# The attention loops of a gated cross-attention block, written out as a straight program

### Which function is being tuned?

```python
def _L0_xattn_ref(query, key, value, adj, mask, Wq, bq, Wk, bk, Wv, bv, Wo, bo):
    ...
    Q = heads(query, Wq, bq)
    K = heads(key, Wk, bk)
    V = heads(value, Wv, bv)
    scores = jnp.einsum('bhqd,bhkd->bhqk', Q, K) / jnp.sqrt(jnp.float32(D))
    scores = scores + adj[None, None, :, :]
    scores = jnp.where(mask == 0, jnp.float32(-jnp.inf), scores)
    weights = jax.nn.softmax(scores, axis=-1)
    out = jnp.einsum('bhqk,bhkd->bhqd', weights, V)
    ...
x = x + jnp.tanh(g_xattn[0]) * _L0_xattn_ref(_layernorm(x, axis=-1), ctx_1024, ctx_1024, ...)
x = x + jnp.tanh(g_ffn[0]) * _L0_ffn_ref(_layernorm(x, axis=-1), ...)
return x
```

### What does the change do?

The three computing engines run all 8 x 64 units as written-out code, with p and r as constants; SyncE and GpSimd run their batches as written-out code. With constant targets, `held_wait` no longer issues its extra increment. The order of the units and of the instructions on each engine, the buffers, and the semaphores' values are the same.

```diff
         def run(eng, step):
 
-            for r in range(LEAD):
-                step(0, r)
-            with eng.Fori(0, NPAIR - 1) as i:
-                for v in range(LEAD, LEAD + PAIR):
-                    step(i + v // PAIR, v % PAIR)
-            for r in range(LEAD, PAIR):
-                step(NPAIR - 1, r)
+            for p in range(NPAIR):
+                for r in range(PAIR):
+                    step(p, r)
...
             batch(0, True)
-            batch(1, False)
-            with sp.Fori(2, B) as b:
+            for b in range(1, B):
                 batch(b, False)
...
             batch(0, True)
-            with pool.Fori(1, B) as b:
+            for b in range(1, B):
                 batch(b, False)
```

### What does the profiler show before the change?

How to read it: one execution, slowest core, us unless ns; L and a number is a source line. 1 busy time by engine, 2 the same in 40 slices (tenths; PEclk the granted TensorE clock), 3 DMA queues, 4 the chain that set the end, 5 groups by cost and what they waited for, 6 DMA issues and landing times. The chain is left out here.

```text
span 1947.9 us, 36359 instructions
## 1 busy us (share of the span) xinstructions
PE 1799.3 (92%) x12280; PEld 1288.7 (66%) x12280; DVE 1516.5 (78%) x2524; ACT 1243.5 (64%) x2154; POOL 537.0 (28%) x476
## 2 busy tenths in 40 slices
PE   8999999999999999989999899994898898998995
PEld 6888876776766767767767677773654653754742
DVE  6455448998988989979989799993767857857757
ACT  3222228998978989979889799993543443443542
POOL 3324222110481102731106611002333123223111
PEclk9999998999999999989999999997999999999997
DMA  7766675331563222743306633106320320320101
GB/s 268 266 226 249 241 243 97 77 75 38 147 170 74 62 64 73 203 78 85 78 24 189 140 78 71 48 11 161 96 71 17 101 85 2 100 86 0 58 1 43
DMA packets 122034, 204.22 MB, mean 105 GB/s; under 512 B 11600, under 2 KB 64080, under 8 KB 121872
## 3 DMA queue, kind: packets, MB, share of 16 engines
q1 hardware_dynamic: 78640, 122.58, 18.9%
q0 software_dynamic: 42128, 77.36, 17.9%
q10 hardware_dynamic: 1104, 2.10, 0.3%
HBM read 143.01 MB, written 58.98 MB: 104 GB/s over the span
## 5 line engine op out<-in xcount | busy, mean ns | idle before, releaser
L759 DVE CUSTOM_DVE_ANT_0 a_neg<-a_sc_ps,am 128x1024 f32<-128x1024 f32 x512 | 622.8, 1217 | 18.7 <-ACT a_prob L708 14.6
L708 ACT ACTIVATE a_prob<-a_neg,a_row_min 128x1024 f32<-128x1024 f32 x512 | 586.5, 1145 | 32.6 <-DVE a_row_min L759 17.1
L624 PE MATMUL a_tr_ps<-a_ident,a_prob 128*128 128x128 f32 x4096 | 553.0, 279 | 36.0 <-ACT a_prob L708 17.3
L624 PEld LDWEIGHTS a_tr_ps<-a_ident,a_prob 128*128 128x128 f32 x4096 | 466.2, 142 | 172.3 <-issue 135.0
L734 DVE COPY a_probT<-a_tr_ps 128x512 f32<-128x512 f32 x512 | 353.7, 691 | 77.4 <-PE a_tr_ps L624 67.2
L688 ACT ACTIVATE a_probT<-a_tr_ps 128x512 f32<-128x512 f32 x512 | 305.5, 597 | 96.1 <-PE a_tr_ps L624 76.5
L555 POOL DMA_DIRECT2D a_q_st<-q_parts x144 | 78.2, 548 | 484.4 <-PE a_sc_ps L612 478.1
L1175 PE MATMUL f_acc<-f_u,f_w 128*128 128x512 f32 x384 | 185.6, 631 | 8.9 <-ACT f_u L1315 8.9
L1175 PEld LDWEIGHTS f_acc<-f_u,f_w 128*128 128x128 f32 x384 | 77.0, 203 | 111.3 <-issue 91.1
L645 PE MATMUL a_o_ps<-a_probT,v_first 128*32 128x256 f32 x2048 | 141.3, 395 | 0.0
L645 PE MATMUL a_o_ps<-a_probT,a_v 128*32 128x256 f32 x2048 | 136.4, 385 | 0.2 <-ACT a_probT L688 0.2
(11 more groups left out here) (211 smaller groups left out, 2921.4 us busy)
## 6 DMA issues: line engine op xcount, KB each, us to landing
a_q_st<-q_parts POOLq DMA_DIRECT2D x144, 128.0 KB, 2.8
k_first<-k_parts POOLq DMA_DIRECT2D x24, 512.0 KB, 7.5
a_k_st<-k_parts POOLq DMA_DIRECT2D x24, 512.0 KB, 7.4
a_m_raw<-mask SPq DMA_DIRECT2D x24, 512.0 KB, 5.3
a_adj_raw<-adj SPq DMA_DIRECT2D x24, 512.0 KB, 6.3
p_x_raw<-x POOLq DMA_DIRECT2D x8, 1024.0 KB, 6.9
k_parts<-p_out_hi SPq DMA_DIRECT2D x32, 256.0 KB, 3.8
k_parts<-p_out_lo SPq DMA_DIRECT2D x32, 256.0 KB, 5.8
```

The source lines that it names most:

```text
L624: last = pe.transpose(tr_ps[:, half, j * P:(j + 1) * P], prob[:, r % NPROB, t * P:(t + 1) * P], ident[:])
L708: act.activation(prob[:, r % NPROB, :], neg[:, r % 2, :], ACT.Exp, scale=-1.0, bias=row_min[:, r % 2:r % 2 + 1], accum_out=row_sum[:, r // ...
L759: dve.tensor_tensor_reduce(out=neg[:, r % 2, :], in0=sc_ps[:, r % 2, :], in1=am[:, 2 * qb + qt, :], scale=-1.0, scalar=3.4e38, op0=ALU.add ...
```

### What were the times without the change?

| | before |
|---|---|
| time, median of 3 runs | 1944.28 us (1942.01 to 1945.09) |
| time of the profiled execution | 1949.61 us |
| its span | 1947.9 us |
| its mean granted TensorE clock | 0.964 of full speed |
| PE (matmul) busy | 1799.3 us, 92% |
| PEld (weight load) busy | 1288.7 us, 66% |
| DVE (VectorE) busy | 1516.5 us, 78% |
| ACT (ScalarE) busy | 1243.5 us, 64% |
| POOL (GpSimd) busy | 537.0 us, 28% |
| instructions in the trace | 36359 |
| DMA queues of kind "instruction" | 1.70 MB and 0.48 MB |

### What was expected?

TensorE was taken to bound the attention stage in steady state; removing its 47 us of non-steady time gave 1944.3 - 47 = 1897 us, plus 2 us for a late fetch, so 1899 us, range 1888 to 1918.

### Did it help?

Change in run time: -2.4%.

The kernel takes 1896.78 us with the change (median of 4 runs, 1890.45 to 1899.07) against 1943.19 us before (median of 4 runs, 1942.01 to 1945.09). The ratio is 0.9755, with a 95% interval of 0.9729 to 0.9782: 46.4 us faster.

A forecast was written before the change was run, and what follows sets the result against it.

The forecast's parts named there:

- the stage: Attention stage, 512 units, 1025.7 us before the change; at the steady rate its 511 steps would take 978.5 us.
- the surplus: About 47 us of the attention stage that are not steady work, said to sit where the loops jump back.
- six holes: TensorE's waits at the six back jumps of the attention loop, 34.6 us in all, claimed to go.
- lower clock and refilling behind them: After the waits at the back jumps: dropped clock and pipeline refilling, the other 12 us of the 47.
- a late fetch: Straight code in the attention stage: an occasional instruction fetch coming late, allowed 2 us.
- The forecast other side: Straight attention code: two fetch stalls per 64 units, 14 replacing six, 7.8 us each, 2007 us; slower by over 0.2%: 0.03.
- Registers and the other loops: Attention loops: register arithmetic costs no TensorE time in steady rate; SyncE's and GpSimd's loop gains are off the path.
- the rival's price: Cost per fetch stall in the slower case, set to a back jump's 47/6 = 7.8 us; slower by over 0.2%: 0.03.

### Why was the prediction right?

The prediction said 1899 us, within 1888 to 1918, and the kernel takes 1896.78 us. Outright: the time lay in the six taken back jumps of the computing engines' loop. In the kernel before, TensorE's branch at the end of a trip took 3.4 to 9.4 us each of the six times it jumped back and 0.083 us the one time it did not, and in 100 us between two jumps TensorE was busy for all 100. With the loop of seven trips turned into seven loops of one trip the kernel took 1897.06 us; that takes away the jumps back, and with them nearly all register arithmetic of the computing engines, so it is the trace that tells these two apart.

- **What bounds the stage.** The prediction took TensorE as the bound, at 1.915 us a unit wherever no jump is near, and priced the stage at 978.5 us. It measured 978.7 us, with TensorE busy in all of every 20 us stretch looked at, at full clock.
- **Where the surplus sits.** It was read as six holes, 34.6 us of TensorE's waits, and 12 us of lower clock and refilling behind them. The split held: beside the 34.6 us of waits, the same matmuls kept TensorE busy for 989.4 us in the attention before and 977.0 us after, 12.4 us less. With TensorE alone in the loop, the six waits came to 31.8 us and the surplus over the straight program to 45.2 us, so 13.4 us followed them.
- **Whether straight code keeps up.** The prediction argued from the 48 units that were already written out, and allowed 2 us for a late fetch. No such wait showed: TensorE's longest wait for transposes in the straight stage was 0.3 us, in stretches where the DMA engines' busy share was 0.83 or 0.88 too. The forecast other side, two stalls of 7.8 us per 64 units and 2007 us, did not come about.
- **Registers and the other loops.** They were said to be off the path. For register arithmetic the 100 us between two jumps bear this out, as it runs there too. No run took it away and kept the jumps, but loops with two jumps instead of six kept 83 to 85% of it and only 57% or 34% of the surplus. For SyncE and GpSimd the kernel with seven loops of one trip bears it out, as it kept their loops and lost nothing. With SyncE's and GpSimd's loops alone written out the kernel took 1937.22 us against 1945.18 us on the same chip, a ratio whose interval (0.9945 to 1.0003) leaves a few us open.
- **The price of one jump.** Only the rival's price used an even 47/6 = 7.8 us a jump. That is a mean of two sizes: in the kernel before, TensorE waited 3.0 us at every other jump and 8.3, 8.3 and 9.0 us at the rest. With two jumps left where the holes had been large the attention took 26.6 us more than the straight program; with two left where they had been small, 16.0 us. Nothing of the predicted sum hung on this, since all six went.

Of the mechanism the runs show this much: six waits of 2.7 to 8.0 us, 31.8 us in all, with the jumps of TensorE alone, and none in the program without a jump back, where 88 and 52 packets of instructions arrived and no wait of TensorE for transposes was above 0.3 us. At each of the six jumps of TensorE alone a packet of q8 started and ended before TensorE went on. That it waited for this packet is the author's reading.

### What carries over to other kernels?

Price a hardware loop with a long body by its back jumps, not by its registers: here six jumps in a body of 64 units (1314 instructions of TensorE, 353 of ScalarE, 362 of VectorE) cost 47 us, and with all the register work between them TensorE was busy for 100 of 100 us. With the short bodies in the projections of this kernel no such wait shows: ScalarE and VectorE loop over 32 and 56 instructions and go on 0.1 to 0.2 us after each jump back, and TensorE, over 180, has a branch of 0.22 us. To price the jumps, find the period in the timeline, take the longest "issue" waits of each engine at the trip boundaries with the lower clock behind them, and compare the whole stage with its steady rate. A longer body with fewer trips already helped (two jumps kept 27 or 16 us of 47), and where a jump had to stay, the moment with little DMA traffic was the cheaper one (8.0 us a jump at a DMA share of 0.13 and 0.16, 13.3 us at 0.81 and 1.04). The engines' loops have to go together: with TensorE's alone left in, 45 of the 47 us stayed, and with ScalarE's alone 32.

### What was not expected of the hardware?

- A jump's wait came in two sizes, at the same jump of the same code: 2.2 to 2.4 us or 7.7 to 7.8 us on ScalarE alone in a loop, 2.7 to 2.9 us or 7.6 to 8.0 us on TensorE alone. The long ones came where the DMA share was high (1.48 to 1.53 around ScalarE's; 1.06, 1.28 and 1.07 around TensorE's, from 578 to 587, 838 to 847 and 1099 to 1108 us; against 0.02 to 0.11 around the short ones). On TensorE the added time passed before the first packet of q8 started (5.6 to 6.0 us after the branch, against 1.0), not in the packet (0.9 to 1.4 us).
- The delay that an engine shows at a jump is no fixed price of that engine. ScalarE waited 7.83, 4.11 and 2.20 us at the three busy jumps of the kernel before, and 7.81, 7.72 and 7.81 us when it looped alone. That is not the other computing engines' doing: with all three of them looping and only SyncE and GpSimd written out, it waited 7.74, 7.64 and 7.55 us. So the lower values go with the loops of SyncE and GpSimd, each read from one execution; how, no run shows.
- By the counts of packets, jumping back brought code that TensorE had already run: on queue q8 the longer, straight program fetched fewer instruction packets (88) than the looping one (104).
- In the kernel before, VectorE went on 0.24 to 0.28 us after its jumps, and ScalarE, in a body of about as many instructions (353 against 362), 2.3 to 8.1 us after its own.
